# Rotary halves in alternate rows, and new engine orders in the attention stage

**Trace summary.** The page is one execution under the profiler, slowest core; times in us unless marked ns, Lnnn a source line. Parts: engine busy times, 40 slices in busy tenths (PEclk is TensorE's granted clock), DMA queues, the critical chain, the costliest instruction groups (busy, mean ns, idle before and its releaser), DMA issues. The chain is left out here.

```text
span 2004.1 us, 35090 instructions
## 1 busy us (share of the span) xinstructions
PE 1637.8 (82%) x9828; PEld 1170.0 (58%) x9829; DVE 829.7 (41%) x1688; ACT 646.4 (32%) x1285; POOL 744.4 (37%) x1138
## 2 busy tenths in 40 slices
PE   2887887878787878788887658987999999988866
PEld 1455555555555555555555435656999999944436
DVE  3645444444454444445444380002333333323354
ACT  2232323333333323232323201112444444422264
POOL 1333334343434333333333147767810000056635
PEclk9989888888888888888888879997999999989989
DMA  6222222222212222222222332221111111189914
GB/s 190 53 64 56 61 57 58 56 62 52 62 51 56 59 55 63 55 63 55 60 58 58 108 110 93 93 85 42 52 51 47 46 47 46 46 262 319 286 36 115
DMA packets 185426, 164.60 MB, mean 82 GB/s; under 512 B 25442, under 2 KB 155876, under 8 KB 185156
## 3 DMA queue, kind: packets, MB, share of 16 engines
q1 hardware_dynamic: 174868, 141.55, 24.9%
q0 software_dynamic: 8320, 17.19, 2.8%
q10 hardware_dynamic: 2208, 5.51, 0.9%
HBM read 78.82 MB, written 43.38 MB: 61 GB/s over the span
## 5 line engine op out<-in xcount | busy, mean ns | idle before, releaser
L401 POOL TENSOR_TENSOR q_turned<-q_turned,rope_sin 128x512 f32<-128x512 f32 x128 | 163.1, 1275 | 404.1 <-DMA q_turned<-q_plain 404.1
L452 PE MATMUL bank_s<-q_rope,k_rope 64*128 64x512 f32 x768 | 227.7, 717 | 0.5 <-DVE q_rope L703 0.5
L597 ACT ACTIVATE attn_outT<-bank_av 128x512 f32<-128x512 f32 x128 | 76.6, 599 | 451.9 <-PE bank_av L468 451.9
L1173 DVE TENSOR_TENSOR slot_rowsT_low<-bank_rowsT,slot_rowsT_high 128x128 fp32r<-128x128 f32 x136 | 39.6, 292 | 398.1 <-ACT slot_rowsT_high L1156 398.1
L494 PE MATMUL bank_mixed<-xnT_high,sign1T 128*128 128x256 f32 x128 | 51.2, 411 | 165.0 <-ACT gelu_h L611 165.0
L692 DVE TENSOR_TENSOR probs<-bank_s,decay 128x1024 f32<-128x1024 f32 x128 | 155.9, 1218 | 64.3 <-PE bank_s L452 64.3
L885 PE MATMUL bank_x<-wtap,x2T_back 128*128 128x256 f32 x512 | 133.6, 406 | 53.7 <-DMA x2T_back<-scratch_x2T 39.1
L697 DVE TENSOR_TENSOR q_rope<-bank_mixed,rope_cos 128x512 f32<-128x512 f32 x128 | 88.2, 689 | 159.8 <-ACT q_plain L605 159.8
L1315 POOL DMA_INDIRECT gathered<-scratch_slot_out,gather_index x128 | 125.0, 977 | 72.4 <-POOL gather_index L1312 50.0
L1137 PE MATMUL bank_result<-w2T,hiddenT 112*128 x1088 | 145.9, 277 | 5.5 <-issue 4.8
L863 POOL DMA_INDIRECT scratch_slot_in<-route_rows,route_index x128 | 126.8, 991 | 55.9 <-issue 55.9
(11 more groups left out here) (252 smaller groups left out, 3553.4 us busy)
## 6 DMA issues: line engine op xcount, KB each, us to landing
q_turned<-q_plain SPq DMA_DIRECT2D x512, 64.0 KB, 2.0
toeplitz<-scratch_kpad SPq DMA_DIRECT2D x32, 1024.0 KB, 7.4
slot_rows<-scratch_slot_in SPq DMA_DIRECT2D x136, 64.0 KB, 1.8
scratch_slot_out<-slot_result SPq DMA_DIRECT2D x136, 64.0 KB, 1.6
k_turned<-k_plain SPq DMA_DIRECT2D x128, 64.0 KB, 2.0
scratch_x2T<-x2T SPq DMA_DIRECT2D x32, 256.0 KB, 2.1
scratch_slot_in<-zero_rows SPq DMA_DIRECT2D x32, 256.0 KB, 2.2
x<-in_x SPq DMA_DIRECT2D x8, 512.0 KB, 7.2
```

The costliest lines, as they stand in the source:

```text
L401: g.tensor_tensor(qr[h % 2][:], qr[h % 2][:], over2(rope_s), ALU.mult).then_inc(qs_ready, 1)
L452: last = t.matmul(bank_s[s % 2][:, side, :], kk[par][r, unit, keys], qf[r, pairs, at], start=True, stop=True)
L597: a.activation(oT[:, 2 * m:2 * m + 2, :], bank_av[:].rearrange("p (i t) -> p i t", i=2), ACT.Copy).then_inc(ot_ready, 1)
```

**Timings so far.**

| what | value |
|---|---|
| time, median of 3 | 2008.67 us (2006.18 to 2010.97) |
| profiled execution: its own time, its span | 2006.12 us, 2004.1 us |
| granted TensorE clock over the span | 0.905 |
| busy: PE, DVE, ACT, POOL | 1637.8, 829.7, 646.4, 744.4 us |
| 600 to 1000 us (first layer): PE busy, granted clock | 325.80 us of 400, 0.86 |
| transfers of q_turned, k_turned | 512 and 128, of 64.0 KB, 2.0 us each from issue to landing |

**Computes.**

```python
xn = layernorm(x)
q, k, v = xn @ Wq.T, xn @ Wk.T, xn @ Wv.T        # 16 heads of q, 4 of k and v, 64 wide
q, k = rope(q), rope(k)                          # x*cos + concat(-x2, x1)*sin
out = decayed_causal_linear_attention(q, k, v)   # k and v shared by 4 heads
x = x + out @ Wo.T + gelu(xn @ bw1.T + b1) @ bw2.T + b2   # bw: sign times a scale
```

**Patch.** Each head's 64 features of q and k are stored with the two halves in turn (0, 32, 1, 33, ...), by a reordering of the rows of Wq and Wk on the host and of the cosine and sine tables. The exchange is then between even and odd partitions, and takes two transfers of 64 partitions each instead of four of 32; the semaphore counts follow. VectorE's cosine products read q_plain and k_plain in SBUF instead of the bank, so TensorE waits for ScalarE's copy (qe_ready, ke_ready) before it uses a bank again, and ScalarE's next copy waits for the cosine product that reads the same buffer. The lists are put in a new order:

- TensorE: first half of the feed-forward input ahead of scores 4 and 5, second half ahead of the first output product
- ScalarE: first gelu directly behind the copies of q 0 and q 1, ahead of the second norm
- GpSimd: second norm and rms ahead of the sine products of q 0 and q 1
- VectorE: residual and second statistics ahead of cosines 1 and the sum of k; first sum of q behind masks 4 and 5

```diff
             def turn(to, plain, signal):
-                for at in range(0, P, HD // 2):
-                    other = at ^ (HD // 2)
-                    sp.dma_start(to[at:at + HD // 2], plain[other:other + HD // 2]).then_inc(signal, 16)
+                for odd in range(2):
+                    sp.dma_start(to[odd:P:2], plain[1 - odd:P:2]).then_inc(signal, 16)
...
             def body(b, par, cur, prev, nxt):        # GpSimd
...
                     g.tensor_tensor(kr[:], kr[:], over2(rope_s), ALU.mult).then_inc(ks_ready, 1)
-                    sines(0, b + 1)
-                    sines(1, b + 1)
                 if prev:
                     wait_apart(pool, (s_c, 1), (agg2, b), (xn2_ready, b - 1))
                     norm(1, b - 1, pl2, rs2)
                     rms(b - 1)
+                if nxt:
+                    sines(0, b + 1)
+                    sines(1, b + 1)
...
                 if prev:                              # TensorE
                     pe.wait_ge(ot_ready, 4 * b)
                     mix_heads(1).then_inc(o_done, 1)
+                if nxt:
+                    pe.wait_ge(qe_ready, 4 * b + 5)
+                    ffn_in(0, G0)
...
                     values(1, b, par)
                 if nxt:
-                    pe.wait_ge(qc_ready, 4 * b + 5)
-                    ffn_in(0, G0)
-                    pe.wait_ge(qc_ready, 4 * b + 6)
+                    pe.wait_ge(qe_ready, 4 * b + 6)
                     project_q(2, G1)
+                    pe.wait_ge(gh_ready, 2 * b + 3)
+                    ffn_in(1, G0)
                 if cur:
                     pe.wait_ge(gh_ready, 2 * b + 2)
                     reach(pe, x1a, b)
                     ffn_out(0, par)
-                if nxt:
-                    pe.wait_ge(gh_ready, 2 * b + 3)
-                    ffn_in(1, G0)
...
-                    act.wait_ge(q_turned[(h - 2) % 4], 64 * b + (64 if h >= 2 else 0))
+                    act.wait_ge(q_turned[(h - 2) % 4], 32 * b + (32 if h >= 2 else 0))
+                    act.wait_ge(qc_ready, 4 * b + h - 1)
...
                     plain(0, b + 1, G0)               # ScalarE
                     plain(1, b + 1, G1)
+                    gelu(0, b + 1, nb, G0)
                 if cur:
                     out_heads(1, b)
...
                     normed(xn2, 1, b - 1, xn2_ready)
                 if nxt:
-                    gelu(0, b + 1, nb, G0)
                     plain(2, b + 1, G1)
                     gelu(1, b + 1, nb, G0)
...
-                v.tensor_tensor(qf[:, 2 * h:2 * h + 2, :], bank[:].rearrange("p (i t) -> p i t", i=2), over2(rope_c), ALU.mult).then_inc(qc_ready, 1)
+                v.tensor_tensor(qf[:, 2 * h:2 * h + 2, :], qsb[h % 2][:], over2(rope_c), ALU.mult).then_inc(qc_ready, 1)
...
                     dve.wait_ge(ke_ready, b + 2)      # VectorE
-                    v.tensor_tensor(kk[1 - par][:], G1[:].rearrange("p (u t) -> p u t", u=UNITS), over2(rope_c), ALU.mult).then_inc(kc_ready, 1)
-                    cosines(0, b + 1, G0)
-                    dve.wait_ge(ks_ready, b + 2)
-                    dve.wait_ge(kc_ready, b + 2)
-                    v.tensor_tensor(kk[1 - par][:], kk[1 - par][:], kr[:], ALU.add).then_inc(k_ready, 1)
-                    cosines(1, b + 1, G1)
+                    v.tensor_tensor(kk[1 - par][:], ksb[:], over2(rope_c), ALU.mult).then_inc(kc_ready, 1)
+                    cosines(0, b + 1)
...
                     statistics(1, b - 1, st2, agg2)
                 if nxt:
-                    rotate(0, b + 1)
+                    cosines(1, b + 1)
+                    dve.wait_ge(ks_ready, b + 2)
+                    dve.wait_ge(kc_ready, b + 2)
+                    v.tensor_tensor(kk[1 - par][:], kk[1 - par][:], kr[:], ALU.add).then_inc(k_ready, 1)
                 if cur:
                     mask(4, b)
                     mask(5, b)
                 if nxt:
+                    rotate(0, b + 1)
                     rotate(1, b + 1)
-                    cosines(2, b + 1, G1)
+                    cosines(2, b + 1)
```

More of the change, by code:

```diff
@@ L399, in sines @@
             def sines(h, b):
-                pool.wait_ge(q_turned[h], 64 * b + 64)
+                pool.wait_ge(q_turned[h], 32 * b + 32)
                 g.tensor_tensor(qr[h % 2][:], qr[h % 2][:], over2(rope_s), ALU.mult).then_inc(qs_ready, 1)
@@ L414, in body @@
                 if nxt:
-                    pool.wait_ge(k_turned, 64 * b + 128)
+                    pool.wait_ge(k_turned, 32 * b + 64)
                     g.tensor_tensor(kr[:], kr[:], over2(rope_s), ALU.mult).then_inc(ks_ready, 1)
-                    sines(0, b + 1)
-                    sines(1, b + 1)
                 if prev:
@@ L512, in body @@
                     project_q(3, G0)
-                    pe.wait_ge(qc_ready, 4 * b + 3)
+                    pe.wait_ge(qe_ready, 4 * b + 3)
                     reach(pe, lg_ready, b - 1)
@@ L524, in body @@
                     if cur:
-                        pe.wait_ge(qc_ready, 4 * b + 4)
+                        pe.wait_ge(qe_ready, 4 * b + 4)
                     for c in range(TPS):
@@ L543, in body @@
                     project_q(0, G0)
-                    pe.wait_ge(kc_ready, b + 2)
+                    pe.wait_ge(ke_ready, b + 2)
                     project_q(1, G1)
@@ L569, in body @@
                     if nxt:
-                        pe.wait_ge(qc_ready, 4 * b + 7)
+                        pe.wait_ge(qe_ready, 4 * b + 7)
                     elif cur:
@@ L643, in body @@
                     act.wait_ge(k_done, b + 2)
-                    reach(act, k_turned, 64 * b + 64)
+                    reach(act, k_turned, 32 * b + 32)
+                    reach(act, kc_ready, b + 1)
                     a.activation(ksb[:].rearrange("p u t -> p (u t)"), G1[:], ACT.Copy).then_inc(ke_ready, 1)
@@ L692, in mask, with cosines @@
                     v.tensor_tensor(pp[s][:], bank_s[s % 2][:], near, ALU.mult).then_inc(mask_ready, 1)
-            def cosines(h, b, bank):
+            def cosines(h, b):
                 dve.wait_ge(qe_ready, 4 * b + h + 1)
                 reach(dve, s_done, 6 * b - 6 + (2, 3, 5, 6)[h])
-                v.tensor_tensor(qf[:, 2 * h:2 * h + 2, :], bank[:].rearrange("p (i t) -> p i t", i=2), over2(rope_c), ALU.mult).then_inc(qc_ready, 1)
+                v.tensor_tensor(qf[:, 2 * h:2 * h + 2, :], qsb[h % 2][:], over2(rope_c), ALU.mult).then_inc(qc_ready, 1)
             def rotate(h, b):
@@ L722, in body @@
                     mask(1, b)
-                    cosines(3, b, G0)
+                    cosines(3, b)
                 if nxt:
@@ L1492, in build_program, with halves_in_turn @@
         mix_and_combine_block(nc, d, w)
+def halves_in_turn(a, axis):
+    shape = a.shape[:axis] + (2, HD // 2) + a.shape[axis + 1:]
+    return np.swapaxes(a.reshape(shape), axis, axis + 1).reshape(a.shape)
 def shape_constants():
@@ L1506, in shape_constants @@
     f = lambda a: np.ascontiguousarray(a, dtype=np.float32)
-    return {"rope_cos": f(np.concatenate([cos, cos])), "rope_sin": f(np.concatenate([sin, sin])), "decay": f(m), "ident": np.eye(P, dtype=np.float32),
+    twice = lambda a: f(np.concatenate([halves_in_turn(a, 0)] * 2))
+    return {"rope_cos": twice(cos), "rope_sin": twice(sin), "decay": f(m), "ident": np.eye(P, dtype=np.float32),
             "flip": f(np.eye(P)[::-1]),
@@ L1516, in layout @@
     by_pair = lambda a: a.reshape(UNITS, 2, HPG, HD, D).transpose(0, 2, 1, 3, 4).reshape(PAIRS, P, D)
-    wq, wo = by_pair(g["L0_attn_Wq"]), by_pair(g["L0_attn_Wo"].T)
+    in_turn = lambda a: halves_in_turn(a.reshape(-1, HD, D), 1).reshape(a.shape)
+    wq, wo = by_pair(in_turn(g["L0_attn_Wq"])), by_pair(g["L0_attn_Wo"].T)
     c = np.ascontiguousarray
@@ L1520, in layout @@
         "x": c(g["L0_attn_x"]), "wq": c(wq.transpose(2, 0, 1)),
-        "wk": c(g["L0_attn_Wk"].T.reshape(D, UNITS, P)),
+        "wk": c(in_turn(g["L0_attn_Wk"]).T.reshape(D, UNITS, P)),
         "wv": c(g["L0_attn_Wv"].T), "wo": c(wo.transpose(1, 0, 2)),
```

**Effect.** Run time went down by 12.4%.

| | before | after |
|---|---|---|
| time, median | 2007.51 us (4 runs) | 1759.95 us (1758.96 to 1760.31, 4 runs) |
| ratio, 95% interval | 1 | 0.8764, 0.8749 to 0.8779 |
| span of the profiled execution, granted clock | 2004.1 us, 0.905 | 1757.7 us, 0.966 |
| last addition of q (end of the first layer's loop) | at 1107.8 us | at 860.7 us |

What follows compares the result with a forecast made beforehand. Bound: a repeating first-stage body of 34.6 us, where TensorE awaits a late gelu. Stop 5.4 plus clock 4.2 us, less 2.4 us, keeps 7.2 us, 31 times, 223 us: 1786 us predicted, range 1750 to 1860 us.

Steps and rivals of the forecast that it cites:

- The late gelu stops TensorE, and the clock drops behind it: First-stage body: TensorE stands 5.44 us before the second feed-forward half, 165.0 us in all; eight score matmuls then take 3.79 us.
- About half of the slow 8.5 us, 4.2 us a body, comes back: TensorE from 510.92 to 519.41 us, behind the stop: if the clock stays up, 4.2 us of each body is saved.
- The gelu ahead of the norm, and the norm ahead of two sine products, are what removes the stop: ScalarE and GpSimd orders: these moves remove the 5.4 us stop; with the 4.2 us of clock, 9.6 us a body.
- The exchange by two transfers and the cosines from SBUF bring under 1 us each, counted inside the gain of the orders: First-stage body: exchange, SBUF cosines, free banks and starts come earlier by under 1 us each, inside the 7.2 us kept.
- The sum: Gain per first-stage body: 9.6 us gone, 2.4 us taken back, 7.2 us kept, 31 times, 223 us.
- 2.4 us a body are lost again to new waits: TensorE in each body: small waits appear where slack was, taking 2.4 us back from the 9.6 us gain.
- The chain of 8.8 us from mixing to scores: From head mixing's end: residual and statistics 1.8, norm and rms 3.75, two sine products of 1.27, last addition 0.7 us.
- An exchange of alternate rows could take twice as long: Rival: k's copy-to-sine-product exchange takes twice 4 us, body about 35.5 us, end 2036 us; chance of slower by over 0.2%: 0.05.

**Why the prediction was right in direction and too low in gain.**

The main cause, outright: in every body TensorE stood 5.4 us before the second half of the feed-forward input, at the end of one chain (exchange of q by SyncE's transfers, two sine products and the second norm on GpSimd, the normalised rows and then the gelu on ScalarE). After standing still it ran 4.7 to 9 us at the lower of its two clock levels (granted clock 0.85 over the body shown, 1.00 after). The change opened that chain, and a body fell from 34.1 us on average to 26.0 us. Of the 247.6 us, 83 us are the clock: with the stop only filled by matmuls whose result is not used, the kernel before took 1923.71 us instead of 2006.75 us. TensorE's busy time, which fell by 98.1 us for the same instructions, puts the clock somewhat higher. The rest is idle time: the stop itself (165.0 us) and a wait of 0.7 us a body on a bank (22.0 us) are gone, and new waits of about 1.6 us a body came.

- "The late gelu stops TensorE, and the clock drops behind it": right. In the trace after no such wait is left, the stop's 165.0 us are gone, and the granted clock of a body is 1.00 instead of 0.85.
- "About half of the slow 8.5 us, 4.2 us a body, comes back": too high. Filling the stop gave 2.8 us a body, and the busy time fell by 3.2 us a body. The 8.5 us were read from one body; in every third body only 4.7 us behind the stop were slow.
- "The gelu ahead of the norm, and the norm ahead of two sine products, are what removes the stop": too narrow. With all else changed, either one does it. With GpSimd's order put back alone the kernel took 1768.03 us, with ScalarE's put back alone 1760.20 us, with both 1869.56 us. The prediction did not see that they stand in for one another, nor that VectorE's early residual was a part of the same chain: with it alone put back the kernel took 1810.82 us.
- "The exchange by two transfers and the cosines from SBUF bring under 1 us each, counted inside the gain of the orders": this is the step that failed. With the exchange alone undone the kernel took 1841.90 us, 82 us or 2.6 us a body more; with the cosines read from the bank as well it took 1929.48 us. These two parts alone, with all orders as before, gave 107.7 us. The sum had priced only the start of k's sine product. It left out that q2's exchange holds up the first norm of the next sequence, and that a bank read late by VectorE holds up the transposes of xn2 by 4.1 us.
- "2.4 us a body are lost again to new waits": the trace after has 0.9 to 1.2 us before the scores and 0.5 to 0.6 us before the transposes of xn, about 1.7 us in a steady body. The chain of 8.8 us from mixing to scores, held against TensorE's own remaining work, named the place of the larger one. It lasts 8.8 us in the trace too (502.69 to 511.54 us), but is made up otherwise: the first scores need only the first of the two sine products, 1.3 us less than was counted, and the first addition of q, 0.7 us in the sum, takes 1.74 us where GpSimd works beside it.
- The sum: 7.2 us predicted and 8.0 us measured for each of 31 bodies; 223 us were forecast, 247.6 us came. The clock was priced 1.0 us a body too high, the new waits 0.7 to 0.8 us too high, and the 0.7 us wait on a bank that also went was left out. That the total came so near is in part luck: the sum priced the stop and its clock and gave them to the orders, but the orders without the exchange and the SBUF cosines gained only 77.3 us.
- "An exchange of alternate rows could take twice as long": it did not. The median from issue to landing is 2.0 us for 64 KB from 32 partitions before and 2.0 us for 128 KB from 64 alternating partitions after. The Trainium skill, "DMA: Bandwidth & Descriptors", section "Anatomy of one DMA — SWDGE (gpsimd) path", gives a fixed cost of about 2.0 us for a transfer, and beside it its bytes at 436 GB/s; by that rule, a fit for transfers issued by GpSimd, an estimate is 2.15 us for 64 KB and 2.3 us for 128 KB. The trace of these, issued by SyncE, agrees on the fixed part and shows no difference for the bytes.

What stays open: how much of the order change belongs to TensorE's own list. With GpSimd's and ScalarE's orders both put back, its order and VectorE's were still new, and that kernel was 29.5 us faster than the one with only the exchange and the cosines changed (1869.56 against 1899.05 us); TensorE's part was not tried apart.

**What to carry to other kernels.**

Where engines work through fixed lists, follow the longest stop of the critical engine back through every list it passes, and price each place where an unrelated, late item stands in front of it: the gain of opening one is seen only when the next is open too (here 107.7 and 77.3 us alone, 247.6 us together), and two of them may replace one another. Price the stop together with the clock behind it; filling the stop with unused matmuls measures the second part by itself. For a transfer count its issues on the queue and who comes last in it, not only the first user.

**What the runs showed of the hardware.**

TensorE's clock followed its stops in a way that durations alone did not foretell. After stops of 1.5 to 1.7 us, once in a body, the granted clock stayed 1.00 (gelu or GpSimd's order alone put back). In the kernel with four transfers a stop of 1.83 us, 9 us after one of 1.16 us, was followed by a clock of 0.66 over 5 us; in the next body a stop of 1.85 us, 9 us after one of 1.27 us, was not. The stops of about 3.4 us in the kernel with the exchange and cosines alone were followed by the lower clock in some bodies, at once or 0.8 us after TensorE had started again, and in others not at all. Before, the 5.4 us stop had it behind it in each of the seven bodies from 600 to 840 us, but for 4.7 us of work in some and for 8.5 to 9 us in others. What decides between these stays open.

VectorE's operations with two SBUF inputs were stretched by GpSimd's work. The mean of q's addition is 1067 ns after, and its median in the kernel before 682 ns. With GpSimd's sine products moved away from it, in the kernel with GpSimd's order put back, the page shows:

```profile
L704 DVE TENSOR_TENSOR q_rope<-q_rope,q_turned 128x512 f32<-128x512 f32 x128 | 85.7, 689 | 1.7 <-POOL q_turned L400 1.5
```

The stretching moved there: the cosine product of q and the sum of k, which now lie beside the sine products, take 1.42 us at 506.87 us and 1.77 us at 508.21 us, against 0.69 us at 504.30 us and 0.68 us at 504.91 us in the kernel after. The median of the sum of k is 1.76 us there and 0.68 us after.

The Trainium skill, "SBUF — State Buffer", section "SBUF: two separate sides", says that VectorE and GpSimd share one pair of SBUF ports as an exclusive lock, and that a VectorE operation with two SBUF inputs blocks against a GpSimd operation that reads SBUF. The trace agrees: the two additions at 509.67 us take 2.87 us, and they lie beside the second sine product and the 1.17 us addition that follows it on GpSimd. In the kernel before, where the cosine products read one input from PSUM, none took longer than 0.69 us.
